# A two-layer transformer block on eight cores: divided GpSimd subtractions, later turned maxima, and router logits with the router stationary

### What is the reference?

```python
xn = _layernorm(x)
scores = softmax(xn @ router_w)                      # (N, 256) @ (256, 8): the logits
topk_scores, topk_idx = top_k(scores, 2)
combine = zeros((N, 8)).at[arange(N)[:, None], topk_idx].add(topk_scores)
y = einsum('enf,efh->enh', silu(xn @ gate_w) * (xn @ up_w), down_w)      # 8 experts
routed = einsum('nh,ne->nh', y, combine)
shared = silu(xn @ shared_gate_w) * (xn @ shared_up_w) @ shared_down_w   # counted as 2 more experts
...
attn = softmax(where(causal, -inf, Q @ K.T) / sqrt(16))                  # 16 heads, 512 own queries a core
```

### Which lines change?

Three things are done. The GpSimd subtraction of an expert's low half becomes six of 128x256. The last two `NT` of a group move behind two and four of the next group's `A` events (for the last group, as many empty places), and the first group keeps its order. The logits become two events: `logitsT`, six matmuls with the 8 columns of the router, padded to 128 by what lies behind them, stationary and 512 tokens moving, of whose output ScalarE copies 8 rows; and, four events later, `logits`, four transposes of these rows. The router's halves lie in a buffer that is used later by others, a memset clears its end, and `spread` no longer puts `routeT` within four events that take all four banks of the ring.

```diff
 def spread(main, other):
-    merged, k = [], 0
+    merged, held, k = [], [], 0
     for i, item in enumerate(main):
         merged += [item] * (item is not None)
         upto = len(other) * (i + 1) // len(main)
-        merged += other[k:upto]
+        split = item is not None and item[0] in ("max0", "exp0") and item[2] % WIDE < WIDE - 1
+        merged += [e for e in other[k:upto] if not (split and e[0] == "routeT")]
+        held += [e for e in other[k:upto] if split and e[0] == "routeT"]
+        if not split:
+            merged, held = merged + held, []
         k = upto
...
 def find_max(g):
             order.append(("N", g, hh // 2))
-    return order + [("NT", g, 2), ("NT", g, 3)]
+        if hh == 0 and k in (1, 3) and g > 1:
+            order.append(("NT", g - 1, 2 + k // 3))
+    return order + [("NT", g, 2), ("NT", g, 3)] * (g == 0)
...
 def attention_order():
     maxima = [e for g in range(1, NG) for e in find_max(g)]
-    per_group, at = len(maxima) // (NG - 1), LEAD
+    maxima += [None] * 2 + [("NT", LASTG, 2), None, None, ("NT", LASTG, 3)]
+    per_group, at = NU + G4 + 2, LEAD
...
-            to += found[cut[m]:cut[m + 1]] + main[m:m + 1]
+            to += [e for e in found[cut[m]:cut[m + 1]] if e] + main[m:m + 1]
...
 def orders():
-    alone += rest[:cut] + [("logits", 0, 0)]
+    alone += rest[:cut] + [("logitsT", 0, 0)]
     beside = rest[cut:]
+    beside.insert(WIDE, ("logits", 0, 0))
...
-        rw_r = sb("rw_r", [P, 2, KD, E], F32R)
...
+        free[0] = hidden_at
+        rw_flat = take([(2 * KD - 1) * E + P], F32R)
+        rw_r = rw_flat[:, 0:2 * KD * E].rearrange("p (a k e) -> p a k e", a=2, k=KD)
...
                 elif kind == "WL" and n < WW:                  # GpSimd
                     pool.wait_ge(s["ehigh_done"], n + 1)
-                    G.tensor_tensor(ww[n % WW][:, 1, :, :], raw[n % 2], ww[n % WW][:, 0, :, :].bitcast(F32),
-                                    ALU.subtract).then_inc(s["elow_done"], 1)
+                    for k in range(KD):
+                        for o in range(0, 3 * FF, FF):
+                            high = ww[n % WW][:, 0, k, o:o + FF].bitcast(F32)
+                            last = G.tensor_tensor(ww[n % WW][:, 1, k, o:o + FF], raw[n % 2][:, k, o:o + FF], high, ALU.subtract)
+                    last.then_inc(s["elow_done"], 1)
...
                         last = low(r[:, 1, :, :], w, r[:, 0, :, :])      # VectorE, weights0
+                    V.memset(rw_flat[:, 2 * KD * E:].bitcast(F32), 0.0)
                     last.then_inc(s["rest_done"], 1)
...
+                elif kind == "logitsT":                        # ScalarE
+                    act.wait_ge(s["lgT_done"], 1)
+                    A.copy(cT8, PS[0:E, BANK[event], :]).then_inc(s["lgT_ready"], 1)
...
+                elif kind == "logitsT":                        # TensorE
+                    pe.wait_ge(s["blow_ready1"], OWN)
+                    three(PS[:, BANK[event], :], lambda a, k: rw_flat[:, (a * KD + k) * E:(a * KD + k) * E + P],
+                          lambda z, k: xb[:, 0, z, k, :], True).then_inc(s["lgT_done"], 1)
                 elif kind == "logits":
-                    pe.wait_ge(s["blow_ready1"], OWN)
+                    pe.wait_ge(s["lgT_ready"], 1)
                     for j in range(OWN):
-                        last = three(PS[:, BANK[event], j * E:(j + 1) * E], lambda a, k: xb[:, 0, a, k, j * P:(j + 1) * P],
-                                     lambda z, k: rw_r[:, z, k, :], True)
+                        last = M.transpose(PS[:, BANK[event], j * E:(j + 1) * E], cT8[:, j * P:(j + 1) * P], ident[0:E, 0:E])
                     last.then_inc(s["lg_done"], 1)
```

More of the change, by code:

```diff
@@ L273 @@
              "exp0": "e0_ready", "pv0": "c0_evac", "leafT0": "llow_ready", "out0": "x2_done",
-             "turn1": "blow_ready1", "logits": "lg_evac", "routeT": "cmbT_ready", "KQ": "kq_evac", "V": "v_evac",
+             "turn1": "blow_ready1", "logitsT": "lgT_ready", "logits": "lg_evac", "routeT": "cmbT_ready", "KQ": "kq_evac", "V": "v_evac",
              "A": "a_maxed", "NT": "nr_ready", "YT": "y_added", "CT": "cn_done", "O1": "wolow_ready"}
@@ L455, in build @@
             "aug_ready ln_ready lnT_done bhigh_ready blow_ready1 kq_done kq_evac parts_ready "
-            "parts_stored v_done v_evac lg_done lg_evac lshifted lprobs_ready cmb_ready cmbT_done cmbT_ready "
+            "parts_stored v_done v_evac lgT_done lgT_ready lg_done lg_evac lshifted lprobs_ready cmb_ready cmbT_done cmbT_ready "
             "cmb_stored stack0 stack1 stack2 stack3 a_scored a_maxed ns_ready nsT_done nr_ready "
@@ L807, in _ @@
                     for m, (r, w) in enumerate(((wout_r, wout_s), (w1_r[:, :, :, :], w1_s), (wo_r[:, :, :, :], wo_s),
-                                                (rw_r[:, :, :, :], rw_s[:, :, :]))):
+                                                (rw_r, rw_s[:, :, :]))):
                         dve.wait_ge(s["high_done"], m + 5)
                         last = low(r[:, 1, :, :], w, r[:, 0, :, :])
+                    V.memset(rw_flat[:, 2 * KD * E:].bitcast(F32), 0.0)
                     last.then_inc(s["rest_done"], 1)
@@ L972, in _ @@
                     for r, w in ((wout_r, wout_s), (w1_r[:, :, :, :], w1_s), (wo_r[:, :, :, :], wo_s),
-                                 (rw_r[:, :, :, :], rw_s[:, :, :])):
+                                 (rw_r, rw_s[:, :, :])):
                         A.copy(r[:, 0, :, :], w).then_inc(s["high_done"], 1)
```

### Where does the old version spend its time?

How to read it: one execution, slowest core, us unless ns; L and a number is a source line. 1 busy time by engine, 2 the same in 40 slices (tenths; PEclk the granted TensorE clock), 3 DMA queues, 4 the chain that set the end, 5 groups by cost and what they waited for, 6 DMA issues and landing times.

```text
span 351.5 us, 6739 instructions; the slowest of 8 cores (344.8 to 351.5 us)
## 1 busy us (share of the span) xinstructions
PE 308.1 (88%) x2532; PEld 231.8 (66%) x2532; DVE 211.6 (60%) x447; ACT 164.8 (47%) x316; POOL 117.1 (33%) x211
## 2 busy tenths in 40 slices
PE   1679989799968998998899999989789899898995
PEld 0659879789957976876688888656454344344454
DVE  2854673756866257325865985778747668577013
ACT  3324555448453216354344663323126566474871
POOL 5156530436737324443565624335320000000000
PEclk9989879688896569989999999999999989899999
DMA  7975659555566400433324359920019300000001
GB/s 177 307 178 108 140 107 196 112 99 99 110 158 144 90 2 3 92 105 112 100 73 120 115 182 180 281 73 0 0 21 189 83 0 4 0 2 0 2 2 60
DMA packets 58353, 33.61 MB, mean 96 GB/s; under 512 B 40149, under 2 KB 52058, under 8 KB 57938
## 3 DMA queue, kind: packets, MB, share of 16 engines
q1 hardware_dynamic: 55762, 29.22, 35.3%
q10 hardware_dynamic: 2496, 3.93, 4.3%
q0 software_dynamic: 64, 0.03, 0.1%
HBM read 25.06 MB, written 8.17 MB: 95 GB/s over the span
## 4 chain that ended last, share of the span: by engine, by line
PE 74%; DVE 10%; ACT 6%; DMA 4%; issue 4%; ACTq 1%; SPq 0%; DVEq 0%
PE PS L1115 39%; PE PS L1329 6%; PE PS L1287 5%; PE PS L1200 5%; PE PS L1311 4%; PE PS L1173 4%; DVE piece L713 2%; DVE nmp L886 2%; DMA piece<-in_w_qkv 2%; PE PS L1211 2%; DMA scr_c<-piece 2%; PE PS L1296 2%; PE PS L1119 1%; DVE piece L858 1%; ACT piece L1086 1%
## 5 line engine op out<-in xcount | busy, mean ns | idle before, releaser
L1115 PE MATMUL PS<-xb,piece 128*128 128x512 f32 (+1 forms) x336 | 83.3, 400 | 10.1 <-DVE piece L858 7.2
L1115 PEld LDWEIGHTS PS<-xb,piece 128*128 128x128 f32 x336 | 62.3, 218 | 23.2 <-issue 6.6
L886 DVE TENSOR_REDUCE nmp<-PS 128x1 f32<-128x512 f32 (+1 forms) x96 | 53.7, 596 | 30.2 <-PE PS L1290 28.1
L1086 ACT ACTIVATE piece<-PS 128x1024 f32<-128x1024 f32 (+3 forms) x64 | 42.8, 706 | 18.6 <-PE PS L1314 10.1
L1115 PE MATMUL PS<-piece,piece 128*128 128x512 f32 (+1 forms) x216 | 46.5, 359 | 0.0
L700 POOL TENSOR_TENSOR piece<-piece,piece 128x512 fp32r<-128x512 f32 x20 | 28.9, 1443 | 42.1 <-ACT piece L1052 42.1
L1115 PEld LDWEIGHTS PS<-piece,piece 128*128 128x128 f32 x216 | 35.3, 196 | 5.2 <-issue 0.3
L1287 PE MATMUL PS<-piece,piece 103*128 103x512 bf16 (+1 forms) x96 | 31.7, 360 | 0.0
L1311 PE MATMUL PS<-piece,piece 103*128 103x512 bf16 (+3 forms) x128 | 30.0, 308 | 1.7 <-ACT piece L1058 0.9
L713 DVE TENSOR_TENSOR piece<-piece,piece 128x128 fp32r<-128x128 f32 (+3 forms) x26 | 22.4, 886 | 14.0 <-ACT piece L1025 13.5
L696 POOL TENSOR_TENSOR piece<-piece,piece 128x512 f32<-128x512 f32 x16 | 21.2, 1328 | 26.1 <-DVE piece L861 26.1
(11 more groups left out here) (158 smaller groups left out, 514.3 us busy)
## 6 DMA issues: line engine op xcount, KB each, us to landing
piece<-in_w_gate SPq DMA_DIRECT2D x10, 256.0 KB, 3.4
piece<-in_w_up SPq DMA_DIRECT2D x10, 256.0 KB, 4.0
piece<-in_w_down SPq DMA_DIRECT2D x10, 256.0 KB, 4.1
scr_qk<-piece SPq DMA_DIRECT2D x8, 256.0 KB, 2.9
piece<-scr_v SPq DMA_DIRECT2D x8, 256.0 KB, 3.8
piece<-scr_cmb ACTq DMA_DIRECT2D x8, 256.0 KB, 3.4
piece<-scr_qk SPq DMA_DIRECT2D x28, 64.0 KB, 2.7
scr_c<-piece ACTq DMA_DIRECT2D x32, 48.0 KB
```

The costliest lines, as they stand in the source:

```text
L886: V.tensor_reduce(nmp[:, hh, i, part:part + 1], PS[:, BANK[event], 0:a_width(i, part)], AX.X, ALU.max).then_inc(s["a_maxed"], 1)
L1086: A.activation(PT[n % 2][:, 2 * p:2 * p + 2, 0:w], PS[:, 2 * p:2 * p + 2, 0:w], ACT.Exp, scale=SCALE).then_inc(s["p_ready"], 1)
L1115: last = M.matmul(to, left(a, k), right(z, k), start=start and n == 0, stop=stop and n + 1 == len(passes))
```

### How long did it take before?

| | before |
|---|---|
| median of 3 runs | 355.78 us (354.66 to 359.02) |
| the profiled execution | 353.28 us, span 351.5 us on its slowest core |
| PE busy (matmul) | 308.1 us, 88% of the span |
| DVE busy | 211.6 us, 60% |
| ACT busy | 164.8 us, 47% |
| POOL busy | 117.1 us, 33% |

### What was predicted before the run?

The prediction took TensorE, busy 88% of the span, to bound the kernel, so its own time and gaps count. Gains of 4, 2.3 and 3 us, together 9.3 us, led to 346.5 us, range 341 to 353 us.

### Did it help?

The kernel now needs 1.4% less time.

The kernel takes 348.54 us (median of 6 runs, 347.78 to 351.85) against 354.50 us before (6 runs). The ratio is 0.9859, with a 95% interval of 0.9822 to 0.9895: faster by 5.0 us (3.7 to 6.3). The ratio is that of the fast runs alone, so it is not quite the quotient of the two medians. The time is within the range of the prediction and the gain inside 2%, to which it gave a chance of 0.33 (over 2%: 0.64); it is about half of the 9.3 us that its sum came to. The profiled execution took 349.77 us, with a span of 348.0 us on its slowest core, which is core 1 here.

The account below looks back on a forecast made before the run.

Parts of the forecast that it names:

- the divided subtractions: First layer, two slots: VectorE's context multiplication gets in after one of GpSimd's six pieces; 2.8 and 1.2 us, together 4 us.
- the logits: Logits: 24 matmuls in 5.02 us become six in 1.65 us and four transposes, at most 0.8 us; 2.3 us gained.
- the later maxima: Turned maxima: of four TensorE waits for VectorE's split, 6.6 us, 5 us can go; 3 us counted, VectorE's maxima also pacing.
- the first slot: First-layer slot where TensorE stands idle 3.39 us as GpSimd's subtraction delays VectorE's context multiplication; 2.8 us expected back.
- the next slot: First-layer slot behind that one, TensorE idle 2.07 us; 1.2 us expected back, some wait for the rest of the chain staying.
- a little more: Whole kernel: if fewer gaps in TensorE's work keep the clock up, a little more time comes back; no figure given.
- The copy between: Logits: the copy between the six matmuls and the four transposes hides behind 32 score matmuls.
- The rest of the sum: Behind the experts: waits on VectorE may take as much as a better clock gives back; no figure given.
- The way to slower: Queued pieces keep VectorE out and add starts, maxima rows come late, logits wait for their copy; gaps grow, 359 us.

### Why was the prediction right in its range and wrong in its sum?

**The main cause.** The prediction took 9.3 us off the kernel before, to 346.5 us: 4 for the divided subtractions, 2.3 for the logits and 3 for the later maxima. Together the three parts gave about that, and a side effect took nearly half of it back. The event inserted for the transposes shifted the merging of two event lists, so that TensorE had one expert product less to do, and other events stood in a different order, just where the experts wait for VectorE. With the merged order of before and all else as changed the kernel takes 344.04 us, 0.9725 of the kernel before (9.7 us of 354.4, with an interval of 7.7 to 11.9), where the change as it was made gives 0.9859 (5.0 us). The stretch among the experts that grew from 31.7 to 35.0 us is 32.0 us in that order. That the parts add up to the forecast is partly luck: the divided subtractions gave less than their 4 us, and the granted clock added to the other two.

**How the order costs time.** The prediction read the diff's parts and not the order that they yield. These are rows of core 0, timeline, around the last score matmuls for the first layer's exponentials (L1200, L1218 after). The wait in question is that of TensorE for the gated product, VectorE's first product on an expert half (L858, L873 after). Before:

```profile
149.02 0.86 PE L1200 MATMUL PS<-piece,piece 24*128 24x128 f32 x8
...
151.82 2.37 PE L1115 MATMUL PS<-piece,piece 128*128 128x512 f32 x6
...
153.98 2.46 PE L1115 MATMUL PS<-xb,piece 128*128 128x512 f32 x6
...
154.28 1.47 ACT L1025 CAST piece<-piece 128x1536 fp32r<-128x1536 f32 x1 [0.74 <-PE PS L1115]
...
155.78 1.76 DVE L713 TENSOR_TENSOR piece<-piece,piece 128x1536 fp32r<-128x1536 f32 x1 [5.57 <-ACT piece L1025]
...
159.59 1.08 PE L1211 MATMUL PS<-piece,piece 128*32 128x128 f32 x32
...
160.93 0.68 DVE L858 SCALAR_TENSOR_TENSOR piece<-piece,PS 128x512 f32<-128x512 f32 x1
```

After:

```profile
143.73 1.56 PE L1133 MATMUL PS<-piece,piece 128*128 128x512 f32 x6
...
145.22 0.85 PE L1218 MATMUL PS<-piece,piece 24*128 24x128 f32 x8
...
148.02 1.66 PE L1133 MATMUL PS<-xb,piece 128*128 128x512 f32 x6
...
149.14 1.48 ACT L1040 CAST piece<-piece 128x1536 fp32r<-128x1536 f32 x1
...
150.65 1.76 DVE L727 TENSOR_TENSOR piece<-piece,piece 128x1536 fp32r<-128x1536 f32 x1 [3.30 <-ACT piece L1040]
...
152.82 1.08 PE L1229 MATMUL PS<-piece,piece 128*32 128x128 f32 x32
...
156.41 0.68 DVE L873 SCALAR_TENSOR_TENSOR piece<-piece,PS 128x512 f32<-128x512 f32 x1
```

From the score matmuls a chain runs over ScalarE's exponentials and its cast of an expert's weights, VectorE's subtraction of 1536 columns and the context's parts to the gated product, without which TensorE may not go on. It takes 11.9 us before (149.02 to 160.93) and 11.2 us after (145.22 to 156.41). TensorE's own work from the score matmuls to that point shrinks much more. Before, it lasts 11.65 us, to 160.67 (159.59 + 1.08), and TensorE stands 1.09 us. After, the product's six matmuls (2.37 us before) have gone ahead of the score matmuls, the six behind them take 1.66 us where they took 2.46 in a lowered clock, and TensorE is through after 8.68 us, at 153.90, and stands 3.33 us. The product is on the chain, too: ScalarE's cast overwrites weights that the product reads, and on this core it waited 0.74 us for it before; that wait is gone.

Moving that one product ahead in an otherwise unshifted order brought this wait, ahead of the seventh expert half, to 3.20 us on all eight cores, against 1.1 to 2.0 us without, and the kernel to 347.65 us. A second group of swaps, by which two more expert products move ahead and a normalization that waits for GpSimd comes between the two halves of an expert's weights, brought the same kind of wait ahead of the ninth expert half from 1.38 to 2.4 us, and the kernel to 346.54 us, by itself; which of these swaps does it was not separated. After such a stand the next twelve matmuls often run at a lower clock: 4.32 us where they take 3.00.

**Step by step.**

- *The divided subtractions, forecast at 4 us.* Alone they gave a ratio of 0.9881 to the kernel before (4.2 us, with an interval of 1.2 to 7.2) and 3.0 us in the stretch they act on, from the score matmuls of the first layer's sixth tile to those of the eighth. VectorE's product for the context, which took as long as GpSimd's instruction ran (3.54 us), took 0.92 us beside the pieces on the same kind of slot, and nowhere more than 0.98 us in these two slots. The forecast of 2.8 us for the first slot was a little high: the distance between the score matmuls of the sixth and the seventh tile fell from 14.4 to 12.2 us with the division alone (medians over the cores). That 1.2 us more would come from TensorE's stand in the next slot was wrong: that stand was 0.8 to 3.2 us on the eight cores before and is 1.5 to 4.0 us with the division alone, where VectorE waits 0.8 to 4.5 us for the context's transfer (up to 2.7 us before). The Trainium skill, "SBUF — State Buffer", section "SBUF: two separate sides", says that VectorE and GpSimd share a pair of ports under a lock that is held for a whole instruction, by a VectorE operation with two SBUF inputs against a GpSimd one that reads SBUF. The trace agrees: the product with two inputs ended 0.29 us after GpSimd's long instruction (98.49 and 98.78 us), and the reciprocal with one input took 0.95 us beside such an instruction, as it does elsewhere (0.94).
- *The logits, forecast at 2.3 us.* The forecast set 24 matmuls at 5.02 us, read on a core whose granted clock was 0.50 while they ran, against six at 1.65 us, read at the full clock. On five of the eight cores the 24 took 2.82 us, and the new form takes 1.64 + 0.41 = 2.05 us, so the work saved at the full clock is 0.8 us. Even so the two kernels that differ in the logits alone, in the order of before, took 344.04 us with the new form and 347.89 us without it (their intervals just overlap), and 3.0 us less from the score matmuls of the sixth tile to the tanh of the fifth expert half. Of this, 1.7 us lie behind the logits' matmuls, where the granted clock was 0.86 to 0.88 on the eight cores with the old form and 1.00 with the new. So the size came out for a reason that the prediction had only as "a little more". The copy between hides, as said. What was missed is that the logits' second event moves the rest of the list.
- *The later maxima, forecast at 3 us.* This step was right. TensorE's last three waits for VectorE's split maxima were 1.69 us each and became 0.46, 0.46 and 0.91 us: 3.2 us, and the 1.8 us that stay are what the prediction left to VectorE's maxima. Alone they took the time to 349.25 us and shortened the stretch from the second attention's first scores to the end from 87.4 to 82.8 us, in the whole change to 83.6; what goes beyond 3.2 us is a granted clock of 0.98 to 1.00 in this stretch, where it was 0.96 to 0.98 (on cores at 1.00 throughout it takes 82.2 us with the later maxima and 85.4 us without).
- *The rest of the sum.* The prediction said that waits on VectorE behind the experts may take as much as the better clock gives back. These waits are where the time went, but not because TensorE came early: with the same early start and the old order they did not grow. It named the place, missed the cause, and put no figure on it; the term that it left at nothing was 3.3 us, between ScalarE's tanh of the fifth expert half and that of the tenth.
- *The way to slower* (pieces that keep VectorE out and add their starts, rows of maxima that come too late, logits that wait for their copy): of these only the pieces' starts showed, 4.50 us on GpSimd where one instruction took 3.45, and TensorE did not wait for them.

### What carries over to other kernels?

Where a program merges two lists of work by position, an event that is put in changes the order of everything behind it; compare the order on each engine before the parts of the change are priced, or put the event in after the merging. A stretch that is balanced between TensorE and a chain over two other engines has no slack: one product of 1.6 to 2.4 us that moved from one side of the chain's start to the other turned into 1.2 to 2.1 us more of waiting. When several parts land in one change, sum the stretches of the trace separately; the one that grew without a changed instruction shows the side effect. And take both prices of a comparison at the same granted clock: on another core of the same trace the 24 matmuls cost 2.82 us and not 5.02.

### What did the hardware show that was not expected?

The six pieces cost GpSimd more than the whole did: 4.50 us for 1536 columns where one instruction took 3.45, about a third more, and it did not matter, since TensorE does not wait for GpSimd's pieces. The padded stationary was cheap too: the six matmuls with the 8 used columns padded to 128 took 1.64 us, the same as six of an expert's (1.65 us).

The granted clock differs from core to core behind the same wait. In the kernel after the change, after 3.32 to 3.33 us of standing ahead of the seventh expert half, the next twelve matmuls took 3.00 us on core 3, 4.3 to 4.5 us on cores 0, 1, 2 and 4, and 5.46 us on cores 5 to 7; the wait itself is the same to 0.01 us. On core 1 the granted clock of the window from 160 to 165 us, which holds that stand and the matmuls behind it, was 0.74 of full speed, against 1.00 just before it (columns: window, its length, busy time and instructions of PE, PEld, DVE, ACT and POOL, granted clock, share of the DMA engines, GB/s):

```profile
155.00:160.00 5.00, 4.70 (x51) 3.56 (x49) 3.04 (x3) 3.33 (x8) 0.00 (x0) 1.00 0.10 25
160.00:165.00 5.00, 1.98 (x5) 1.63 (x6) 3.02 (x6) 2.09 (x5) 2.55 (x2) 0.74 0.62 175
```

Why some cores kept the clock and others did not was not tried.
